# A mixture-of-experts kernel: up-weights placed by DMA into four slots instead of by ScalarE into two

**Trace summary.** The page is one execution under the profiler, slowest core; times in us unless marked ns, Lnnn a source line. Parts: engine busy times, 40 slices in busy tenths (PEclk is TensorE's granted clock), DMA queues, the critical chain, the costliest instruction groups (busy, mean ns, idle before and its releaser), DMA issues.

```text
span 445.0 us, 12097 instructions
## 1 busy us (share of the span) xinstructions
PE 381.9 (86%) x3031; PEld 358.5 (81%) x3032; DVE 304.2 (68%) x1337; ACT 283.6 (64%) x966; POOL 250.0 (56%) x500
## 2 busy tenths in 40 slices
PE   6998999999999303379999999999999999999980
PEld 4898999999998202269999999999998998999970
DVE  2597989989988689934444666666656666666660
ACT  2676777777776312157777787777777778666640
POOL 2135565565555557532333477777777777744544
PEclk9999999999999655569999999999999999999995
DMA  2345122122121100011100111111111111100000
GB/s 65 120 133 156 57 65 73 55 67 73 53 69 39 38 25 0 6 27 27 27 23 23 27 45 43 42 49 42 43 42 43 43 42 43 38 25 25 20 25 29
DMA packets 26108, 21.00 MB, mean 47 GB/s; under 512 B 3160, under 2 KB 24032, under 8 KB 26080
## 3 DMA queue, kind: packets, MB, share of 16 engines
q1 hardware_dynamic: 21984, 12.00, 9.3%
q0 software_dynamic: 4096, 8.66, 6.8%
HBM read 12.00 MB, written 8.65 MB: 46 GB/s over the span
## 4 chain that ended last, share of the span: by engine, by line
PE 52%; issue 16%; POOL 11%; DVE 9%; ACT 5%; DMA 3%; ACTq 2%; POOLq 1%; SPq 0%; DVEq 0%
PE bank L807 17%; PE bank L724 7%; PE bank L816 6%; PE bank L700 6%; POOL out_dram L517 5%; PE bank L688 3%; PE bank L716 3%; PE bank L690 3%; ACT w_now L629 2%; DVE blkhot L1039 2%; PE bank L744 2%; DVE rowhot L1042 2%; DMA row_in<-rows,aim_at 2%; POOL row_in L498 2%; PE bank L683 2%
## 5 line engine op out<-in xcount | busy, mean ns | idle before, releaser
L807 PE MATMUL bank<-xT_all,w_now 128*128 x1248 | 170.7, 280 | 7.5 <-ACT w_now L629 5.3
L807 PEld LDWEIGHTS bank<-xT_all,w_now 128*128 128x128 f32 x1248 | 153.3, 193 | 14.7 <-issue 14.1
L629 ACT ACTIVATE w_now<-w 128x512 f32 x156 | 97.2, 623 | 31.8 <-issue 31.8
L1086 DVE TENSOR_TENSOR gated<-act,bank 128x256 f32<-128x256 f32 x156 | 65.3, 418 | 62.8 <-ACT act L614 60.6
L816 PE MATMUL bank<-w2s,gated 128*128 x624 | 95.3, 276 | 0.1
L498 POOL DMA_INDIRECT row_in<-rows,aim_at x64 | 63.1, 986 | 57.0 <-ACT aim_at L619 41.7
L816 PEld LDWEIGHTS bank<-w2s,gated 128*128 128x128 f32 x624 | 82.0, 192 | 0.3 <-issue 0.3
L614 ACT ACTIVATE act<-bank 128x256 f32<-128x256 f32 x156 | 59.3, 380 | 33.0 <-PE bank L807 30.9
L517 POOL DMA_INDIRECT out_dram<-res,token x64 | 63.8, 996 | 28.0 <-issue 14.5
L1095 DVE SCALAR_TENSOR_TENSOR rows_all<-bank,rows_all 128x128 f32 x156 | 54.1, 347 | 29.0 <-issue 19.7
L431 POOL TENSOR_TENSOR var<-mv,eps_col 128x2 f32<-128x2 f32 x32 | 6.3, 196 | 67.8 <-DVE mv L959 67.8
(11 more groups left out here) (143 smaller groups left out, 672.8 us busy)
## 6 DMA issues: line engine op xcount, KB each, us to landing
rows<-x SPq DMA_DIRECT2D x32, 136.0 KB, 1.9
xin<-in_L_attn_x_dram SPq DMA_DIRECT2D x32, 128.0 KB, 2.2
w<-in_L_ffn_w_dram SPq DMA_DIRECT2D x2, 1024.0 KB, 5.6
w2s<-in_L_ffn_w_dram SPq DMA_DIRECT2D x2, 512.0 KB, 4.8
row_in<-rows,aim_at POOLq DMA_INDIRECT x64, 2.5
out_dram<-res,token POOLq DMA_INDIRECT x64, 2.3
w_in<-in_L_attn_W_qkv_dram SPq DMA_DIRECT2D x1, 192.0 KB
gate_in<-in_L_ffn_gate_w_dram SPq DMA_DIRECT2D x1, 4.0 KB
```

Source lines behind the costliest of these rows:

```text
L629: act.activation(w_now[:, k], w13_flat[:, bass.ds(expert, WE)], ACT.Copy).then_inc(w_placed, 1)
L807: ins = pe.matmul(h_ps[k][:, c * P:(c + 1) * P], w_now[:, k, c * P:(c + 1) * P], xT_flat[:, bass.ds(column, P)], start=True, stop=True)
L1086: ve.tensor_tensor(gated[:, 2 * m.half + k], act1[:, k], h_ps[k][:, HC * P:2 * HC * P], ALU.mult)\
```

**Starting point.**

- median time, 3 runs: 447.23 us
- span of the profiled execution: 445.0 us
- TensorE busy: 381.9 us (86%)
- VectorE busy: 304.2 us (68%)
- ScalarE busy: 283.6 us (64%)
- GpSimd busy: 250.0 us (56%)
- copy of weights, ScalarE, line 629: 156 times, 623 ns each, 97.2 us
- mean DMA traffic: 47 GB/s

**Computes.**

```python
def _L0_ffn_ref(hidden_states, gate_w, w1, w2, w3):
    E, K, D, H = (8, 2, 128, 256)
    ...
    scores = jax.nn.softmax(x @ gate_w.T, axis=-1)
    top_scores, sel = jax.lax.top_k(scores, K)
    ...
    y = _grouped_swiglu(x_sorted, counts, w1, w2, w3)   # silu(x w1[e]) * (x w3[e]) @ w2[e]
    weighted = y * scores_sorted[:, None]
    out = jnp.zeros((N, D), x.dtype).at[tok_sorted].add(weighted)
    return out.reshape(hidden_states.shape)
x = L0_attn_x
x = _layernorm(x + _L0_attn_ref(x, L0_attn_W_qkv), axis=-1)
x = _layernorm(x + _L0_ffn_ref(x, L0_ffn_gate_w, L0_ffn_w1, L0_ffn_w2, L0_ffn_w3), axis=-1)
```

**Change tried.** ScalarE no longer copies weights and no longer loads expert numbers. SyncE, idle in this stage, loads four expert numbers a turn and begins one SBUF-to-SBUF DMA of 256 KB for each item. `w_now` has four slots, each with its own semaphore, and the DMA into a slot waits until the up of the item four before has ended. TensorE's up waits for the slot's DMA and, for the first 64 steps, for a new semaphore that says that ScalarE has kept the block.

```diff
-        w_now = sb("w_now", [P, 2, WE])
+        w_now = sb("w_now", [P, 4, WE])
...
+            def place_weights(turn, first):
+
+                experts = load_values(sp, picks, exp_tab[0:1, bass.ds(turn * 4, 4)], [TOP_EXPERT] * 4)
+                for k in range(4):
+                    if not first:
+                        sp.wait_ge(h_ready, (turn - 1) * 4 + k + 1)
+                    sp.dma_start(w_now[:, k], w13_flat[:, bass.ds(experts[k], WE)]).then_inc(w_placed[k], 16)
+
+            sp.wait_ge(e_loaded, 16 * (2 + HC))
+            sp.wait_ge(items_known, 1)
+            place_weights(0, True)
+            place_weights(1, False)
+            with sp.Fori(2, ITEMS // 4) as turn:
+                place_weights(turn, False)
...
-                act.activation(w_now[:, k], w13_flat[:, bass.ds(expert, WE)], ACT.Copy).then_inc(w_placed, 1)
...
-                    if k == 0 and m.half == 0 and (m + 1).valid(STEPS):
-
-                        expert[:] = load_values(act, experts, act_tab[0:1, bass.ds((m + 1).number * 2, 4)],
-                                                [TOP_EXPERT] * 4)
-                    if (m + 1).valid(STEPS):
-                        place_w(k, expert[m.half * 2 + k])
...
-                pe.wait_ge(w_placed, m.number * 2 + (k + 1))
+                slot = 2 * m.half + k
+                pe.wait_ge(w_placed[slot], (m.quarter * 2 + m.offset // 2 + 1) * 16)
+                if m.valid(BLOCKS):
+                    pe.wait_ge(block_kept, (m + 1).number)
                 for c in range(2 * HC):
                     ins = pe.matmul(h_ps[k][:, c * P:(c + 1) * P],
-                                    w_now[:, k, c * P:(c + 1) * P],
+                                    w_now[:, slot, c * P:(c + 1) * P],
                                     xT_flat[:, bass.ds(column, P)], start=True, stop=True)
```

More of the change, by code:

```diff
@@ L233, in attention_moe @@
         ve_tab = sb("ve_tab", [1, ITEMS + 4, 2], I32)
-        act_tab = sb("act_tab", [1, ITEMS + 2], I32)
+        exp_tab = sb("exp_tab", [1, ITEMS], I32)
         rows_all = sb("rows_all", [P, BLOCKS + 1, ROW])
@@ L336, in attention_moe @@
         turned = sem("turned")
-        w_placed = sem("w_placed")
+        block_kept = sem("block_kept")
+        w_placed = sems("w_placed", 4)
         h_ready = sem("h_ready")
@@ L405, in _ @@
             steps(sp, *WHOLE, LAST, step)
+            picks = [sp.alloc_register(f"pick{k}") for k in range(4)]
+            def place_weights(turn, first):
[10 more added lines that the diff above has]
+                place_weights(turn, False)
         @block.gpsimd
@@ L609, in keep_block @@
                 act.activation(xT_all[:, bass.ds(n.number, 1), :], blkT_ps[n.half][:, None, 0:P], ACT.Copy)
-                act.activation(rows_all[:, bass.ds(n.number, 1), :], row_in[:, n.slot, None, :], ACT.Copy)
+                act.activation(rows_all[:, bass.ds(n.number, 1), :], row_in[:, n.slot, None, :], ACT.Copy)\
+                    .then_inc(block_kept, 1)
             def silu(m, k):
@@ L624, in address @@
                     .then_inc(token_ready, 1)
-            def place_w(k, expert):
-                act.activation(w_now[:, k], w13_flat[:, bass.ds(expert, WE)], ACT.Copy).then_inc(w_placed, 1)
-            experts = [act.alloc_register(f"expert{k}") for k in range(4)]
-            expert = []
             def step2(m):
@@ L657, in _ @@
                 aim(At(0, n))
-            act.wait_ge(e_loaded, 16 * (2 + HC))
-            act.wait_ge(items_known, 1)
-            expert[:] = load_values(act, experts, act_tab[0:1, 0:4], [TOP_EXPERT] * 4)
             for k in range(2):
@@ L664, in _ @@
                 keep_block(At(0, k))
-                place_w(k, expert[k])
             steps(act, *WHOLE2, LAST2, step2)
@@ L850, in _ @@
             ve.memset(pe_tab[:], 0)
-            ve.memset(act_tab[:], 0)
             ve.memset(ve_tab[:], 0).then_inc(made_v, 1)
@@ L1072, in _ @@
             tabled(ve.tensor_copy(cell_i[:], bank[1][0:1, 0:ITEMS]))
-            ve.tensor_scalar(act_tab[:, 0:ITEMS], cell_i[:], E - 1, WE.bit_length() - 1,
+            ve.tensor_scalar(exp_tab[:, 0:ITEMS], cell_i[:], E - 1, WE.bit_length() - 1,
                              ALU.bitwise_and, ALU.logical_shift_left).then_inc(items_known, 1)
@@ L1076, in _ @@
             tabled(ve.tensor_scalar(blk_i[:], cell_i[:], E.bit_length() - 1, None, ALU.logical_shift_right))
-            ve.tensor_copy(pe_tab[:, 2:ITEMS + 2, 0], act_tab[:, 0:ITEMS])
+            ve.tensor_copy(pe_tab[:, 2:ITEMS + 2, 0], exp_tab[:, 0:ITEMS])
             ve.tensor_scalar(pe_tab[:, 0:ITEMS, 1], blk_i[:], float(P), None, ALU.mult).then_inc(items_known, 1)
```

**Forecast.** Expert-stage steps were taken as bound by late weight copies early and late, by GpSimd between. Gains of 3.1 and 2.8 us, nothing in the middle, less 1 to 2 us for later first weights: net about 4, 443.0 us (438 to 451).

**Outcome.** New time over old: 0.984, so faster.

The changed kernel takes 439.64 us (median of 4 runs, 438.55 to 441.49) against 447.21 us of the kernel before beside it: a ratio of 0.984, 95% interval 0.982 to 0.986, or 7.6 us less. The profiled execution's span fell from 445.0 to 437.6 us.

A forecast was written before the change was run, and what follows sets the result against it.

The forecast's parts named there:

- excess of a step over TensorE's floor: Expert stage before about 250 us: a step takes 3.00 us, about 0.17 over the floor, put down to ScalarE's load and copy.
- The floor: TensorE's own pace for a step of two items in the expert stage, read as 2.84 us between two up-groups.
- early stretch: Expert stage before about 250 us, GpSimd only gathering: about 18 steps at 0.17 give back 3.1 us.
- last stretch: Expert stage after 375 us, gathers ended: TensorE waits for the weight copy, 2.8 us in all, to be given back.
- The middle: Expert stage from about 250 to 375 us: GpSimd sets the pace at 3.13 us a step, so the gain is nothing.
- The first weights: Start of the expert stage: the first weights come by a transfer, put at 1 to 2 us later.
- the transfers keep up: Expert stage: 256 KB needs about 0.9 us of an item's 1.42; slots come free about 4.7 us ahead; no wait expected.
- The rival: New DMA traffic makes GpSimd's 40 saturated steps 0.2 us longer, adding 8 us, ending at 451 us; slower overall given 0.30.

**Why the prediction was right, and where it fell short.**

It forecast 443.0 us (438 to 451) and faster; the kernel takes 439.64. The direction and the range were right, with the time near the range's fast end; the forecast gain was 4.2 us and the measured one 7.6.

The main cause of the measured outcome: in the kernel before, ScalarE's load of four expert numbers into its registers held its queue for 914 ns (median) every second step, because it began 8 bytes off a multiple of 16; the weight copy behind it came late and TensorE waited for it. With the table of numbers moved by two entries and nothing else changed, the load took 309 ns and the kernel 438.4 us; with the load left out, 438.0; with four slots filled by ScalarE itself and the load long, 438.7. All three have ScalarE's 97 us of copies and no DMA of weights. In the changed kernel TensorE waits for weights once, at the start. So the change gains by decoupling TensorE from a late copy; that a DMA does it, and that ScalarE is free, adds nothing that the times show.

Point by point:

- The excess of a step over TensorE's floor was put down to ScalarE's register load and weight copy. The load was the cause; the copy came late only behind it, and the copies alone cost nothing (438.0 us with all of them and no load). The floor, the shortest step of TensorE, was read from a pair of ups with a small stall between them, 2.84 us; undisturbed it is 2.79. (By these rows the excess is 12.01 / 4 - 2.84 = 0.16 and not 0.17 us.)
- The early stretch was to give back 3.1 us, 18 steps at 0.17. It gave 4.9 (63.56 to 58.64 us for items 1 to 43): about 0.21 a step by the lower floor, or 3.8, and another 1.1 in the first six items (9.49 to 8.39). How much of this 1.1 the late copy made is open. The trace before shows TensorE idle for one late copy there, 0.42 us; but its granted clock also rises within these items, from 0.50 to 1.00, and with the table moved and the load short they took 9.53 us, the clock at 0.50 up to almost 198 us instead of 196.5.
- The last stretch was to give 2.8 us, the idle time that the trace puts down to the copy. This term was mis-sized: it gave 3.9 (45.26 to 41.32). The idle time is counted from modelled ends of matmuls; from the start of a down (w2) to the start of the next up a late copy cost 0.50 us where 0.34 was shown as idle, and the trace counts eight such waits.
- The middle was to give nothing, because GpSimd sets the pace. Right: four steps took 12.52 us before and after, and the middle took 1.0 us more, perhaps because TensorE came earlier to the same queue. With the second norm's deviation taken off GpSimd, and its power of -1/2 left out, the step there fell from 3.14 to 2.84 us and the time to 433.1 us.
- The first weights were to come 1 to 2 us later: the first up began 1.13 us later, right. Of that, 0.85 us is longer idle time of TensorE ahead of it (1.58 for 0.73).
- That the transfers keep up: right, though a slot comes free 4.6 us ahead by the prediction's own rows (4 x 1.42 - 1.06) and not 4.7. TensorE waited once for one, at the start. With two slots in place of four the transfers did not keep up and the kernel took 530.5 us. 156 transfers brought 40.9 MB; they took 35.2% of 437.6 us less the 9.3% of 445.0 us of before, 112.6 us of all 16 engines, or 0.72 us each (0.9 had been estimated).
- The rival, that the new traffic makes GpSimd's saturated steps longer, did not happen: its period there did not move (12.52 us). A relative of it was seen in the early stretch. In two of three traces with full transfers into four slots a few gathers landed late, and items 7 to 43 took 53.4 us in both instead of the 50.25 of the changed kernel's own trace. One of the two was the changed kernel with the second norm's deviation taken off GpSimd. The other was the changed kernel with ScalarE made to do its loads and copies again for nobody: 444.3 us, and 438.2 with each transfer cut to a quarter and ScalarE's work as it was. So the late gathers need the transfers' full bytes, and ScalarE's work alone does not make them. All four runs with that work and full transfers took 443.1 us or more, the changed kernel 438.6 to 441.5; why these kernels have the late gathers and the changed kernel's trace has none is open and was not tried.

The changed kernel's median is 1.2 us above that of the kernel before with only its table moved (439.64 to 438.44), but the runs of the two overlap and their profiled executions differ by 0.4 us (437.6 to 437.2). There the first up comes 1.4 us later (193.31 to 191.90) and the first six items win back 1.1 of it. The changed kernel's runs spread over 2.9 us, which late gathers could explain, but that is not shown.

**What to carry to other kernels.**

When an engine is idle "for issue" (it waits for nothing that the profile shows) ahead of an operation that another engine waits for, look at what its queue does there before taking work off the engine: here a 0.6 us shorter register load was worth as much as moving 97 us of copies away. Try such a load at a multiple of its own size (16 bytes here; no other size was tried off its multiple), or place the operand one step earlier. And size a stall by start-to-start distances of an undisturbed and a disturbed pair, not by the idle time alone, when the waiting engine is pipelined.

**What the runs showed of the hardware.**

- A load of four 4-byte numbers from SBUF into an engine's registers took 309 ns (median) where it began at a multiple of 16 bytes from the start of its table and 914 to 916 ns where it began 8 bytes off one, on ScalarE in four kernels without weight transfers; 299 ns on SyncE at a multiple of 16. Loads of eight numbers by TensorE and VectorE, at multiples of 32 bytes, took 592 to 598. The ratio of 914 to 309 is about three; what happens inside is not shown. The Trainium skill, page "DMA: Bandwidth & Descriptors", section "Latency and other measured facts", gives a floor of about 600 ns for a `tensor_load`, the operation of these rows; the 309 ns here are below it, and the measurement decides.
- With the full transfers in flight TensorE's loads of eight numbers had a median of 812 ns, against 593 before; no row of TensorE's waits names them. ScalarE's load of four, at a multiple of 16 bytes, had a median of 547 ns with full transfers and 310 with a quarter of their bytes.
- TensorE's granted clock was 0.50 (1.2 GHz) when the expert stage began and rose to 1.00 (2.4 GHz) within its first six items, between 196.4 and 199.5 us in these traces: eight passes of an up took 2.07 us before and 1.06 after. The engine's work ahead of the rise was the first two or three ups.
- One 256 KB transfer from SBUF to SBUF landed in 2.3 us (median) with at most two of them in flight. 40.9 MB in 112.6 us of all 16 engines is 363 GB/s. The Trainium skill, page "DMA: Bandwidth & Descriptors", section "Where 436 GB/s comes from", names 435 GB/s as the limit of transfers between SBUF and SBUF; the 363 GB/s here stay under it.
